# Cross-attention with cosine similarity: order of the work at the beginning and at the seam between rows and keys

### What is the reference?

```python
def proj(t):                                   # 8 heads of 128, inputs of 512
    x = layer_norm(t, ln_g, ln_b) @ w_in.T
    ...
f_q, f_k, f_v = (proj(q), proj(k), proj(v))    # q: layer norm of x, 32 x 100 rows; k = v = ctx, 32 x 722 rows
cosine_sim = dots / (qn[..., :, None] * kn[..., None, :])
q_ratio = 2.0 * jnp.minimum(q_var, 1.0) / (q_var + 1.0)        # k_ratio alike
var_component = jnp.einsum('hqn,hqm->hqnm', q_ratio, k_ratio)
feat_corr = ...                                # 128 x 128 correlation of the centred rows, per head
cov_component = cosine_sim * decorr_scale      # exp(-5 * norm of feat_corr)
weights = softmax(h1 @ wp_w2.T + wp_b2)        # small network on the mean features
mixed = cw * cosine_sim + vw * cov_component + ww * var_component
out = einsum('hqnm,hqmd->hqnd', mixed, f_v) ... @ w_out.T + b_out
x = x + out
idx = jnp.argmax(jax.nn.log_softmax(logits) + gumbel)
x = x + layer_norm(x) @ W[idx] + b[idx]        # the routed layer
```

### What does the change do?

Three parts. (1) On SyncE at the seam each turn of rows stands ahead of the turn of hats that it followed, and the last turn of hats stands behind a load and a turn of keys. (2) The beginning has another order on all engines: VectorE takes the largest entry of the gain and the bias between the reductions of the weights, its moments of tiles 0 to 2 stand elsewhere, the small constants (`INV_A` and so on) are computed by GpSimd, the choice of the routed layer comes in step 1; GpSimd multiplies all heads in one go; TensorE projects the first half of tile 0 chunk by chunk ahead of the last turns of the second half of the weights. (3) The routed weights are scaled by GpSimd in steps 12 to 15 instead of by ScalarE; the steps of the other pieces move by one.

```diff
@@ -572,9 +572,9 @@
                     if has(i + XR):
                         sp.wait_ge(q_xhat, i + 1)
                         sp.dma_start(xin[:, i % XR, :], xf[rows(i + XR), :]).then_inc(q_ld[i % XR], 16)
-                    if i == 2:
+                    if i == 3:
                         routed.append(load_routed())
-                    if i == 3:
+                    if i == 5:
                         load_routed_bias(routed[0])
                     if 3 <= i < QT - 2:
                         query_hat_turn(i - 3)
@@ -593,15 +593,14 @@
 
                 def key_step(T):
                     if T == CB - 2:
+                        query_turn(QT - 2, 1 - LASTQ)
                         query_hat_turn(QT - 5)
-                        query_turn(QT - 2, 1 - LASTQ)
+                        query_turn(QT - 1, LASTQ)
                         query_hat_turn(QT - 4)
-                        query_turn(QT - 1, LASTQ)
+                        key_turn(0)
                         query_hat_turn(QT - 3)
-                        key_turn(0)
+                        key_turn(1)
                         query_hat_turn(QT - 2)
-                        key_turn(1)
-                        query_hat_turn(QT - 1)
                         sp.wait_ge(q_fc, QT)
                     row, n = tiles[T]
                     if T < XR - 2:
@@ -611,6 +610,8 @@
                     sp.dma_start(cin[0:n, T % CB, :], ctxf[row:row + n, :]).then_inc(k_ld[T % CB], 16)
                     if T >= CB - 2:
                         key_turn(T - 2)
+                    if T == CB - 2:
+                        query_hat_turn(QT - 1)
                 over_tiles_of_keys(key_step)
                 for T in (NKT - 2, NKT - 1):
                     key_turn(T)
@@ -757,10 +758,13 @@
                     for c in parts:
                         nc.gpsimd.tensor_tensor(f_raw[:, c, :], f_raw[:, c, :], f_last if c < CH - 1 else f_last3, ALU.subtract).then_inc(f_sub, 1)
 
-                def routed_low(parts):
-                    for c in parts:
-                        pool.wait_ge(f_hi, c + 1)
-                        nc.gpsimd.tensor_tensor(fl[:, c, :], f_raw[:, c, :], fh[:, c, :], ALU.subtract).then_inc(f_lo, 1)
+                def routed_scaled(c):
+                    pool.wait_ge(f_scaled, 1)
+                    nc.gpsimd.tensor_tensor(f_raw[:, c, :], f_raw[:, c, :], col(FSC).to_broadcast([P, DIM]), ALU.mult).then_inc(f_sc, 1)
+
+                def routed_low(c):
+                    pool.wait_ge(f_hi, c + 1)
+                    nc.gpsimd.tensor_tensor(fl[:, c, :], f_raw[:, c, :], fh[:, c, :], ALU.subtract).then_inc(f_lo, 1)
 
 
                 pool.memset(ident[:, :], 0.0).then_inc(ident_ready, 1)
@@ -780,13 +784,21 @@
                 for h in range(H):
                     pool.wait_ge(ld_w[h // 2], 16)
                     pool.tensor_tensor(w_g[:, h, :], w_raw[:, h, :], g_bc, ALU.mult).then_inc(w_gain, 1)
-                    if h == H - 3:
-                        query_low(0, 0)
-                        query_sum_rows(0, 0)
+                query_low(0, 0)
+                pool.wait_ge(w_power, 4)
+                alpha = chain(pool, w_alpha)
+                alpha(pool.tensor_scalar(col(INV_A), col(WP), 1.0 / XS, None, ALU.mult))
+                alpha(pool.tensor_tensor(col(INV_A2), col(INV_A), col(INV_A), ALU.mult))
+                alpha(pool.tensor_scalar(col(C_NUM), col(INV_A2), 1.0 / (D - 1), None, ALU.mult))
+                alpha(pool.tensor_scalar(col(C_DENK), col(C_NUM), 0.5, None, ALU.mult))
+                alpha(pool.tensor_scalar(col(C_DENQ), col(C_NUM), 0.5 / QR_SCALE, None, ALU.mult))
+                query_sum_rows(0, 0)
                 query_low(1, 1)
                 pool.wait_ge(w_bias, H)
                 query_sum_rows(1, 1)
                 def query_step(i, k):
+                    if 14 <= i < 14 + CH:
+                        routed_low(i - 14)
                     if has(i - 1):
                         query_parts(i - 1, 1 - k)
                         query_ratio(i - 1, 1 - k)
@@ -797,10 +809,10 @@
                         key_low(i + 2 - QT)
                     if has(i - 1):
                         query_hat_low(i - 1, 1 - k)
-                    if 3 <= i < 3 + CH:
-                        routed_minus_last((i - 3,))
-                    if 13 <= i < 13 + CH:
-                        routed_low((i - 13,))
+                    if 4 <= i < 4 + CH:
+                        routed_minus_last((i - 4,))
+                    if 12 <= i < 12 + CH:
+                        routed_scaled(i - 12)
                 over_tiles(0, QT - 1, query_step)
 
                 def correlations_off_diagonal(g, second):
@@ -875,9 +887,15 @@
                 def query_proj(i, k, half):
                     pe.wait_ge(q_th[k], query_turned(i))
                     wait(pe, q_qcl, 2 * i + half - 3)
-                    if i == 0:
-                        pe.wait_ge(wt_lo, 4 * half + 4)
                     project(Q_PR[(2 * k + half) % 4], xTh[:, k], xTl[:, k], P, half).then_inc(q_proj, 1)
+
+                def first_query_proj(half):
+                    pe.wait_ge(q_th[0], query_turned(0))
+                    at = slice(half * HW, half * HW + HW)
+                    for c in range(CH):
+                        pe.wait_ge(wt_lo, half * CH + c + 1)
+                        last = split_product(Q_PR[half], P, xTh[:, 0, c, :], xTl[:, 0, c, :], wh[:, c, at], wl[:, c, at], c == 0, c == CH - 1)
+                    last.then_inc(q_proj, 1)
 
                 def query_correlate(i, k):
 
@@ -1005,9 +1023,9 @@
                         last = nc.tensor.transpose(ZT[0:3 * FR, at:at + P], zf[:, s].rearrange("p c b k -> p (c b k)"), ident[:, :])
                     last.then_inc(z_t, 1)
 
-                def turn_weights(half, chunks):
-
-                    for k in range(HH):
+                def turn_weights(half, chunks, heads=range(HH)):
+
+                    for k in heads:
                         if CH - 1 in chunks:
                             pe.wait_ge(w_bias, half * HH + k + 1)
                         pe.wait_ge(w_sub, half * HH + k + 1)
@@ -1045,15 +1063,17 @@
 
                 pe.wait_ge(ident_ready, 2)
                 pe.wait_ge(const_ready, 1)
+                turn_weights(0, range(CH - 1), (0, 1))
                 turn_tops(w_bound, MAX, col(WMAXP), TOPS)
-                turn_weights(0, range(CH - 1))
+                turn_weights(0, range(CH - 1), (2,))
                 spread_top(w_bound, TOP_THERE, cf[0:1, WTOP:WTOP + 1], TOP)
+                turn_weights(0, range(CH - 1), (3,))
                 turn_weights(0, (CH - 1,))
                 turn_weights(1, range(CH - 1))
+                first_query_proj(0)
                 pe.wait_ge(w_power, 1)
                 turn_weights(1, (CH - 1,))
-                query_proj(0, 0, 0)
-                query_proj(0, 0, 1)
+                first_query_proj(1)
 
                 def query_step(i, k):
                     if i == 0:
@@ -1370,13 +1390,9 @@
                     act.wait_ge(ot_pe, h + 1)
                     nc.scalar.activation(woT[:, h, :], banks[0][:, :], ACT.Copy).then_inc(ot_act, 1)
 
-                def routed_high(parts):
-                    act.wait_ge(f_scaled, 1)
-                    for c in parts:
-                        nc.scalar.activation(f_raw[:, c, :], f_raw[:, c, :], ACT.Copy, scale=col(FSC)).then_inc(f_sc, 1)
-                    for c in parts:
-                        act.wait_ge(f_sc, c + 1)
-                        nc.scalar.activation(fh[:, c, :], f_raw[:, c, :], ACT.Copy).then_inc(f_hi, 1)
+                def routed_high(c):
+                    act.wait_ge(f_sc, c + 1)
+                    nc.scalar.activation(fh[:, c, :], f_raw[:, c, :], ACT.Copy).then_inc(f_hi, 1)
 
 
                 act.dma_start(logits_t, ffn_logits.rearrange("(a n) -> a n", a=1)).then_inc(ld_route, 16)
@@ -1398,30 +1414,26 @@
                     act.wait_ge(w_neg, h + 1)
                     nc.scalar.activation(w_g[:, h, 0:DIM - 1], w_g[:, h, 0:DIM - 1], ACT.Identity, bias=last_col[:, h:h + 1]).then_inc(w_sub, 1)
 
-                less_last(0)
-                less_last(1)
+                for h in range(HH + 1):
+                    less_last(h)
                 query_deviation(0, 0)
-                less_last(2)
+                less_last(HH + 1)
                 query_normalise(0, 0)
                 query_high(0, 0)
-                less_last(3)
-                less_last(4)
                 act.wait_ge(w_power, 4)
                 for n in range(CH - 1):
                     weights_high(n)
-                less_last(5)
+                for h in range(HH + 2, H):
+                    less_last(h)
+                weights_high(CH - 1)
                 query_deviation(1, 1)
-                weights_high(CH - 1)
-                less_last(6)
                 query_normalise(1, 1)
                 query_high(1, 1)
-                less_last(7)
```

(81 more changed lines are left out.)

### What did one profiled run look like?

How to read it: one execution, slowest core, us unless ns; L and a number is a source line. 1 busy time by engine, 2 the same in 40 slices (tenths; PEclk the granted TensorE clock), 3 DMA queues, 4 the chain that set the end, 5 groups by cost and what they waited for, 6 DMA issues and landing times.

```text
span 1647.2 us, 38402 instructions
## 1 busy us (share of the span) xinstructions
PE 1598.1 (97%) x10831; PEld 882.3 (54%) x10831; DVE 1341.1 (81%) x5433; ACT 1215.2 (74%) x3467; POOL 1138.3 (69%) x3048
## 2 busy tenths in 40 slices
PE   4998899999999999999999999999999999999999
PEld 2544445555555555555555555555555555544444
DVE  7888888898898888988888889888889888754444
ACT  5788777787888888888888888888888888522222
POOL 5778757887787777777877777778778777522121
PEclk9999999999999999999999999999999999999999
DMA  5878743333333333333433333333333333033333
GB/s 172 174 151 154 145 94 78 74 84 78 81 82 80 82 81 78 87 78 81 86 80 81 79 82 84 81 81 85 81 78 88 78 82 71 19 99 99 97 96 96
DMA packets 344866, 150.56 MB, mean 91 GB/s; under 512 B 308322, under 2 KB 309245, under 8 KB 344656
## 3 DMA queue, kind: packets, MB, share of 16 engines
q1 hardware_dynamic: 340908, 141.30, 39.1%
q10 hardware_dynamic: 3748, 6.82, 1.1%
HBM read 67.16 MB, written 6.55 MB: 45 GB/s over the span
## 4 chain that ended last, share of the span: by engine, by line
PE 79%; DVE 9%; POOL 4%; issue 4%; ACT 2%; DMA 1%; SPq 0%; POOLq 0%; DVEq 0%; ACTq 0%
PE bank L234 20%; PE bank L235 20%; PE bank L236 20%; PE bank L939 5%; PE bank L941 5%; DVE hb L248 2%; PE bank L955 2%; PE bank L988 1%; PE bank L997 1%; PE bank L989 1%; DVE scratch L1653 1%; DVE scratch L1588 1%; DVE scratch L1599 1%; DVE bst L1544 1%; DVE scratch L1578 1%
## 5 line engine op out<-in xcount | busy, mean ns | idle before, releaser
L234 PE MATMUL bank<-wh,scratch 128*128 128x512 f16 (+1 forms) x1656 | 630.2, 381 | 19.8 <-DVE scratch L1599 11.5
L235 PE MATMUL bank<-wl,scratch 128*128 128x512 f16 (+1 forms) x1656 | 629.9, 380 | 0.0
L236 PE MATMUL bank<-wh,scratch 128*128 128x512 f16 (+1 forms) x1656 | 629.6, 380 | 0.0
L1294 ACT ACTIVATE scratch<-bank,rc 128x128 f16<-128x128 f32 (+2 forms) x1456 | 395.1, 382 | 66.8 <-DVE rc L1643 44.2
L1653 DVE SCALAR_TENSOR_TENSOR scratch<-bank,rc,scratch 128x128 f16<-128x128 f32 (+2 forms) x1456 | 389.5, 341 | 41.5 <-ACT scratch L1294 41.5
L248 DVE BATCH_NORM_STATS2 hb<-bank 128x6 f32<-128x128 f32 (+1 forms) x1656 | 346.0, 277 | 14.5 <-PE bank L236 12.0
L236 PEld LDWEIGHTS bank<-wh,scratch 128*128 128x128 f16 (+1 forms) x1656 | 165.4, 100 | 194.0 <-issue 2.6
L234 PEld LDWEIGHTS bank<-wh,scratch 128*128 128x128 f16 (+1 forms) x1656 | 165.2, 100 | 183.0 <-issue 19.7
L235 PEld LDWEIGHTS bank<-wl,scratch 128*128 128x128 f16 (+1 forms) x1656 | 165.4, 100 | 152.5 <-issue 2.6
L688 POOL TENSOR_TENSOR scratch<-xh,scratch 128x512 f16<-128x512 f32 (+1 forms) x182 | 210.1, 1155 | 19.8 <-ACT scratch L1270 19.7
L939 PE MATMUL bank<-scratch 128*128 128x132 f16 (+3 forms) x1616 | 204.5, 220 | 2.8 <-POOL scratch L710 2.6
(11 more groups left out here) (275 smaller groups left out, 2692.9 us busy)
## 6 DMA issues: line engine op xcount, KB each, us to landing
scratch<-in_ctx_dram SPq DMA_DIRECT2D x181, 256.0 KB, 2.9
scratch<-in_x_dram SPq DMA_DIRECT2D x50, 256.0 KB, 3.0
scratch<-scratch SPq DMA_TRANSPOSE x462, 2.4
out_dram<-scratch ACTq DMA_DIRECT2D x25, 256.0 KB, 2.3
qu<-in_L_xattn_w_in_dram SPq DMA_DIRECT2D x4, 512.0 KB, 7.6
qu<-in_L_xattn_w_out_dram SPq DMA_DIRECT2D x1, 2048.0 KB, 11.2
qu<-in_L_ffn_W_dram SPq DMA_DIRECT2D x1, 1024.0 KB
qu<-scratch SPq DMA_TRANSPOSE x50, 3.3
```

Source lines behind the costliest of these rows:

```text
L234: nc.tensor.matmul(bank[0:n, :], hi, w_hi, start=start, stop=False, skip_group_check=True)
L235: nc.tensor.matmul(bank[0:n, :], hi, w_lo, start=False, stop=False, skip_group_check=True)
L236: return nc.tensor.matmul(bank[0:n, :], lo, w_hi, start=False, stop=stop, skip_group_check=True)
L1294: last = nc.scalar.activation(kh[0:n, k, h, 2:RC], bank[0:n, n_h * D:n_h * D + D], ACT.Copy, scale=rc[0:n, k, h:h + 1])
```

### How fast was the old version?

| what | before |
|---|---|
| median of 3 runs | 1649.46 us (1647.98 to 1652.5) |
| the profiled execution's own time | 1648.89 us |
| its span | 1647.2 us |
| PE (TensorE matmul) busy | 1598.1 us, 97% |
| DVE (VectorE) busy | 1341.1 us, 81% |
| ACT (ScalarE) busy | 1215.2 us, 74% |
| POOL (GpSimd) busy | 1138.3 us, 69% |

### Did it help?

New time over old: 0.9985, so close to no change.

| | before | after |
|---|---|---|
| median | 1650.61 us (21 runs) | 1647.67 us (21 runs) |
| ratio after/before | | 0.9985, 95% interval 0.9978 to 0.9991 |
| span of the profiled execution | 1647.2 us | 1645.9 us |

The account below looks back on a forecast made before the run. TensorE was taken as the limit behind the seam, with VectorE, GpSimd and TensorE all nearly full in the query stage. Terms -5 - 3.5 + 1 = -7.5 us gave 1642 us, between 1636 and 1648.5 us.

Parts of the forecast that it names:

- 5 us at the beginning: Beginning: about 2.7 us leaves VectorE's path and the first half's projection overlaps making the second half's weights; 5 us less.
- 3.5 us at the seam: Seam: TensorE's 4.72 us wait for a turn shortens by 2.5 us, plus about 1 us less slow clock.
- 1 us lost on GpSimd: Routed weights: GpSimd takes four scalings of about 1.2 us, with about 1 us in 10 free; 1 us more.
- a gain that the prediction had counted: Beginning: moments of tile 2, 0.68 us or about 1.0 with small operations, leave the front of the last low halves.
- The prediction named the choice: Step 1: VectorE gets the choice of the layer, so part of the beginning's gain may go again; no size given.
- The strongest way to the other side: GpSimd limits steps 12 to 17, losing 4 us; later hat turns hold buffers; all but 2 us of start swallowed; 1650 us.
- the forecast 2.5 us: Seam: one pair of turns of hats less ahead takes about half off TensorE's 4.72 us wait for a turn.
- The prediction took slow clock away at the seam: Seam: about 1 us of slow clock behind TensorE's wait for a turn of rows goes away.

### Why was the prediction wrong: VectorE and GpSimd set the pace, and each gain met them?

The main cause of the outcome: the new beginning brings about 3.3 us, and the scaling moved to GpSimd takes 2.9 us of it away; the seam adds 1.0 us in the trace. "Lead" below is by how much earlier than in the kernel before VectorE starts on a tile. The sum -3.3 + 2.9 - 1.0 = -1.4 us fits the two profiled executions from which it is read (1647.2 to 1645.9 us), so it is no second proof; the medians of 21 runs give about 2.5 us (ratio 0.9985, 0.9978 to 0.9991), at least 1.5 us. With the beginning alone the kernel took 1646.8 us (ratio 0.9976, 0.9967 to 0.9985); with beginning and seam but the scaling on ScalarE 1645.65 us (0.9972, 0.9961 to 0.9983, which overlaps with the change's own interval); with each scaling on GpSimd done twice 1652.18 us (1.0016, 1.0007 to 1.0025).

**The direction was right, the size was not.** 7.5 us were forecast, from 5 us at the beginning, 3.5 us at the seam and 1 us lost on GpSimd. All three terms were mis-sized, all to the same side: by 1.7, 2.5 and 1.9 us in the traces. Each was priced by the work that left one engine or by the wait that it would shorten, and not by what the engines that set the pace, VectorE and GpSimd, would then do.

**Beginning, forecast 5 us, kept 3.3 us.** The mechanism held: the maxima and the moments left VectorE's path, the first product came 7.7 us earlier, and VectorE reached tile 0 5.3 us earlier. But 2 us of this went by tile 8, of which 1.3 us in step 1. There VectorE waited 0.91 us for GpSimd, which does the low half and the row sum of tile 2 ahead of the variance terms of tile 0; before, GpSimd had done these while TensorE was still projecting. This is the other side of a gain that the prediction had counted: the moments of tile 2, taken from in front of the last low halves of the weights, now start at 31.02 us instead of 26.80 us, and GpSimd gets its low half of that tile at 34.66 instead of 33.09 us. That link is read from the trace; no run moved the moments back. And the choice of the routed layer had been made, in 0.87 us, while VectorE would else have waited for TensorE's first products (it still waited 0.38 us for them). Now it takes 1.25 us in a full step; 0.77 us of that filled waits which the step had before (0.29 and 0.48 us). The prediction named the choice, but gave it no size. Put ahead of step 0 it was not measurably better or worse: the wait of 0.91 us stayed, and the kernel took 0.9962 of before (0.9949 to 0.9975) against 0.9972. From tile 8 to the seam the lead stayed at 3.3 us with the beginning alone, and the times of that kernel, 0.24% or about 4.0 us under before, agree within their interval. How the last 0.7 us between tiles 1 and 8 divide, among steps with pieces of other work that moved by one, was not separated.

**Routed weights, forecast 1 us lost, lost 2.9 us.** The step that failed was to count the free time of GpSimd from a stretch of 10 us and then grant it to each step. A step with a low half had used up that time already: GpSimd waited only 0.32 us in it where it waited 1.40 us in the step without one, and the tile took 7.0 us against 6.94 us. And three tiles held a scaling and a low half, not two as the prediction counted by steps, since a scaling stands at the end of its step and a low half at the beginning of the next. A scaling of 1.04 us on top made three tiles of 8.03, 8.00 and 7.97 us, with VectorE waiting 0.98 us for GpSimd's variance terms. The first scaling, in a step without a low half, was free (7.00 us). Done twice, the scalings made tiles of 8.09, 9.10, 9.08 and 9.09 us. On ScalarE a scaling had taken 0.71 us and held nobody up: back there, the tiles took 7.0 us again. The strongest way to the other side that the prediction named, GpSimd full in these steps at a loss of 4 us, was thus the better picture of this part. The Trainium skill ("GPSIMD Engine Reference", section "Engine selection") advises VectorE over GpSimd for elementwise work on a tile and calls GpSimd about twice as slow with two inputs; here the comparison is with ScalarE, 1.04 us to 0.71 us, and what counted was less this ratio than that GpSimd was full. The trace bears out the page's factor: an addition of two inputs of 128x512 f32 took 1.27 us on GpSimd and 0.64 us on VectorE (there with one input from PSUM).

**Seam, forecast 3.5 us, kept about 1 us.** The turn did come earlier: TensorE's wait for it fell from 4.72 to 1.41 us, by more than the forecast 2.5 us. The step that failed was to take this wait as lying on TensorE's own path. VectorE sets the pace of the query stage, and the long wait had held it up by only 2.66 us (its lead rose from 0.38 to 3.04 us from tile 22 to 24). TensorE, now early, had to wait 3.21 us for VectorE at the first tile of keys. Behind that wait the records show the low clock level of 1.2 GHz: products at 0.63 instead of 0.38 us, a granted clock of 0.80 over the next 5 us, and twelve products in 4.28 instead of 2.58 us. That is 1.7 us back. The prediction took slow clock away at the seam; it only moved to behind another wait. By the Trainium skill ("TensorE: Matmul & The Clock Gate", section "What's actually happening") the clock follows how busy the engine has lately been, and the trace agrees: low behind 3.21 us of idling, full again while the products ran. The late products then delayed the load of the fifth tile of keys, whose buffer is free only after the last correlation products: it was issued at 219.63 us, 1.54 us earlier than before, while VectorE was 2.45 us ahead there (the reciprocal of key tile 0 at 218.24 instead of 220.69 us), and so waited 3.94 us instead of 2.93 us. The lead was 1.43 us at key tile 1, of which 0.38 us had come with it from the query stage. These last links, from the slow products to the late load and to VectorE's wait, are read in order of time from one trace; the kernel with the seam alone shows the same waits and the same loss (lead 3.03 to 1.45 us). With the seam alone the kernel took 1650.27 us beside 1650.34 us before (1.0000, 0.9991 to 1.0009), so 3.5 us are ruled out and 1 us is neither shown nor denied by the times. With the old order at the seam put back in the changed kernel it took 1650.03 us (0.9997), which in the trace is a loss of 1.6 us. So the order is worth more behind the new beginning than on its own: the old one, reached earlier, gives back another 0.6 to 0.7 us of the lead.

**What stays open.** Leads of single executions change by up to 1.7 us through the key stage, without any difference in the program there. In two kernels, the beginning alone and the scaling done twice, most of it is one event: just behind 96 products of one column, which take 2.4 us, and without idle time in the records, TensorE falls to 1.2 GHz, and the lead falls by 1.7 us. The kernel before runs the same 96 products at the same place, and its clock stays at 1.00. What decides between the two was not tested. With the scaling on ScalarE the lead falls from 3.77 to 2.06 us in several small steps (0.38 and 0.47 us the largest) with the clock at 1.00 there, and for these no cause was found. Effects under 1 us can't be told from such changes.

### What carries over to other kernels?

Where several engines are each some nine tenths busy, take the period of one step from the trace for every kind of step, and ask of each operation that moves in which step it lands and what that step already holds: here the same 1.04 us cost nothing in one step and its full length in the next three. Shortening a wait of the engine with the most work is worth only what it delays the engine that sets the pace; read the difference in the pace-setter's starts, not the wait. And an engine brought ahead of the pace-setter waits somewhere else, where TensorE may fall to the low clock and give back part of the gain.

### What did the runs show of the hardware?

Three things were not expected. A GpSimd multiply of 128x512 f32 by a broadcast column took 1.04 us, somewhat less than the 1.2 us that the prediction had put, where ScalarE took 0.71 us for the same scaling. Single executions of kernels with identical key stages come apart by up to 1.7 us there, as large as most of the effects looked for. And TensorE's clock fell to its low level not only behind idle time: in two of the eight profiled executions it went from 1.00 to 0.50 while the records show TensorE busy all the time, just behind 96 products of a single column, and most of the next dozen products of 512 columns took 0.63 instead of 0.38 us; in the other six the clock stayed at 1.00 at this place.
